# Order of the x products, the attention product and the T products on TensorE, and of two evictions on ScalarE

## What was changed

Of the eight x products of a step, four go ahead of the attention product's first piece and four stay behind it. On ScalarE the relu of piece 0 goes ahead of the first half of the output's normalisation, and the relu of piece 1 goes ahead of the copy of q (`q_out_rows`) and of the normalisation's second half. In step 0, T products 0 and 1 go from the middle of the attention's eight pieces to right behind the z products, ahead of the x products. No operation is added or left out, and no semaphore count is changed.

```diff
@@ attention() of step 0, TensorE
                         if k == 1:
                             turn_q()
-                        if k == 3:
-                            t_product(0)
-                            t_product(1)
@@ step(), TensorE
+                if at(p, 0):
+                    t_product(0)
+                    t_product(1)
+                if new:
+                    for k in range(4):
+                        wx_product(k)
                 if l0 and p > 0:
                     agg_product(0)
                 if new:
-                    for k in range(8):
+                    for k in range(4, 8):
                         wx_product(k)
@@ step(), ScalarE, steps 1 to 14
                     xw_and_att_hi()
+                    relu_tile(q, 0)
                     o_norm(0)
-                    relu_tile(q, 0)
+                    relu_tile(q, 1)
                     if new:
                         q_out_rows()
                     o_norm(1)
-                    relu_tile(q, 1)
                     if new:
                         uv_columns(r)
```

## The computation

```python
# layer 0: attention over the 512 columns of one graph x[b]
q, k = wq @ x[b], wk @ x[b]
att  = softmax(leaky(q[None, :] + k[:, None]), axis=-1)
x1   = layernorm(x + relu(adj @ (x[b] @ att.T) + bm))
# layer 1: two kernels between the 256 rows of one graph
z_l, z_g, v = x1 @ W_lang.T, x1 @ W_grav.T, x1 @ W_V.T
A_l = max(cos(z_l, z_l), 0), zero diagonal, masked by adj, rows normalised
A_g = exp(-|z_g - z_g'|^2 / (2 sigma^2)), the same
out = layernorm(x1 + ((w A_l + (1 - w) A_g) @ v) @ W_O.T)
```

## Baseline

| what | value |
|---|---|
| time, median of 3 runs | 1025.31 us (1024.17 to 1027.19) |
| profiled execution: its time, its span | 1025.82 us, 1023.7 us |
| TensorE matmul busy | 982.8 us (96%) |
| VectorE, ScalarE, GpSimd busy | 773.3 us (76%), 631.8 us (62%), 396.8 us (39%) |
| chain that ended last, by engine | PE 64%, ACT 10%, DVE 8%, issue 4%, DMA 3%, POOL 2% |
| TensorE's waits for xw_lo, in all | 2.2 us, 5 times, longest 1.1 us |
| granted TensorE clock, mean | 0.997 of full speed |

### Profiler output for the unedited kernel

How to read it: one execution, slowest core, us unless ns; L and a number is a source line. 1 busy time by engine, 2 the same in 40 slices (tenths; PEclk the granted TensorE clock), 3 DMA queues, 4 the chain that set the end, 5 groups by cost and what they waited for, 6 DMA issues and landing times.

```text
span 1023.7 us, 17374 instructions
## 1 busy us (share of the span) xinstructions
PE 982.8 (96%) x5953; PEld 593.1 (58%) x5953; DVE 773.3 (76%) x2370; ACT 631.8 (62%) x1228; POOL 396.8 (39%) x373
## 2 busy tenths in 40 slices
PE   8998999999999999999999999999999999999997
PEld 5655647456564745656475564746556474655663
DVE  5886795959778596877859687695977869597657
ACT  2766666575766657676665766656576665757423
POOL 0524443343534334353433444344253534435201
PEclk9999999999999999999999999999999999999999
DMA  7010221404133140412315041141313314132211
GB/s 267 1 42 22 66 60 63 124 20 126 43 104 83 64 124 8 123 57 84 103 63 124 1 129 58 64 124 61 85 42 105 83 63 124 55 51 83 42 42 41
DMA packets 87655, 77.31 MB, mean 76 GB/s; under 512 B 64704, under 2 KB 65552, under 8 KB 85776
## 3 DMA queue, kind: packets, MB, share of 16 engines
q1 hardware_dynamic: 86896, 76.04, 26.0%
q10 hardware_dynamic: 672, 0.17, 0.1%
HBM read 43.52 MB, written 16.95 MB: 59 GB/s over the span
## 4 chain that ended last, share of the span: by engine, by line
PE 64%; ACT 10%; DVE 8%; issue 4%; DMA 3%; POOL 2%; ACTq 0%; DVEq 0%; POOLq 0%
PE bank L306 20%; PE bank L308 20%; PE bank L307 19%; ACT z_hi L788 3%; ACT att_hi L707 3%; PE bank L538 3%; DMA ab_row<-ab_line 2%; DVE o_stat L1124 2%; POOL att_lo L1677 2%; DVE z_lo L1369 2%; ACT bank L696 1%; DVE att L1253 1%; PE bank L573 1%; ACT o L857 1%; PE bank L313 1%
## 5 line engine op out<-in xcount | busy, mean ns | idle before, releaser
L1677 POOL TENSOR_TENSOR att_lo<-att,att_hi 128x512 f16<-128x512 f32 x128 | 149.4, 1170 | 81.2 <-ACT att_hi L707 80.6
L306 PE MATMUL bank<-ht_hi,z_hi 128*128 128x256 f16 x512 | 139.5, 272 | 5.1 <-ACT y L736 5.1
L308 PE MATMUL bank<-ht_hi,z_lo 128*128 128x256 f16 x512 | 139.5, 273 | 0.0
L307 PE MATMUL bank<-ht_lo,z_hi 128*128 128x256 f16 x512 | 139.5, 273 | 0.0
L1647 POOL TENSOR_TENSOR att_lo<-h,att_hi 128x512 f16<-128x512 f32 x60 | 74.1, 1257 | 115.9 <-ACT att_hi L834 70.8
L1663 POOL TENSOR_TENSOR x_lo<-x_in,x_hi 128x1024 f16<-128x1024 f32 x28 | 59.2, 2132 | 144.7 <-ACT x_hi L830 144.7
L1369 DVE TENSOR_TENSOR z_lo<-bank,z_hi 128x512 f16<-128x512 f32 x128 | 87.5, 684 | 27.3 <-ACT z_hi L788 26.8
L788 ACT ACTIVATE z_hi<-bank 128x512 f16<-128x512 f32 x128 | 75.9, 593 | 44.3 <-PE bank L308 44.0
L306 PE MATMUL bank<-att_hi,xw_hi 128*128 128x512 f16 x224 | 85.4, 381 | 15.0 <-POOL att_lo L1677 15.0
L1253 DVE SCALAR_TENSOR_TENSOR att<-ab_row,u_col,bank 128x512 f32<-128x512 f32 x120 | 87.8, 742 | 14.4 <-ACT bank L696 11.4
L306 PE MATMUL bank<-wvo_hi,ht_hi 128*128 128x512 f16 x256 | 97.0, 379 | 0.0
(11 more groups left out here) (216 smaller groups left out, 2453.7 us busy)
## 6 DMA issues: line engine op xcount, KB each, us to landing
x_in<-in_x SPq DMA_DIRECT2D x16, 1024.0 KB, 5.2
out_y<-o SPq DMA_DIRECT2D x30, 512.0 KB, 5.4
ab_row<-ab_line SPq DMA_DIRECT2D x14, 1024.0 KB, 4.8
uv_row<-q_line SPq DMA_DIRECT2D x14, 512.0 KB, 4.4
agg_t<-in_wl SPq DMA_DIRECT2D x4, 256.0 KB, 3.7
y<-in_wg SPq DMA_DIRECT2D x1, 1024.0 KB, 9.4
o<-in_wv SPq DMA_DIRECT2D x1, 1024.0 KB, 11.6
h<-in_woT SPq DMA_DIRECT2D x1, 1024.0 KB, 13.8
```

The source lines that it names most:

```text
L306: pe.matmul(dst, ah, bh, start=(i == 0 and first), stop=False, skip_group_check=skip)
L307: pe.matmul(dst, ah, bl, start=False, stop=False, skip_group_check=skip)
L308: last = pe.matmul(dst, al, bh, start=False, stop=(i == n - 1), skip_group_check=skip)
L1677: pool.tensor_tensor(att_lo[:, n[0], n[1], :], att[:, g % 3, :], att_hi[:, n[0], n[1], :], ALU.subtract).then_inc(s["att_lo_done"], 1)
```

## Measured

The edit saved 2.5% of the run time.

The changed kernel takes 1000.06 us (median of 4 runs, 999.08 to 1001.61) against 1026.25 us (4 runs, 1024.17 to 1027.5): the ratio is 0.9748, with a 95% interval of 0.9725 to 0.9771. Its profiled execution took 1001.61 us with a span of 999.5 us at a granted TensorE clock of 0.998 of full speed, against 0.997 before.

A forecast was written before the change was run, and what follows sets the result against it. TensorE was taken to bound the kernel, waiting once or twice a step; 1.6 us a step, 21 us in 13 steps, plus 3 us in step 0, led to 1001 us, range 995 to 1010 us.

The forecast's parts named there:

- The wait for the attention matrix: Behind the last z product: 1.06 us lost; four x products fill it, about 1.0 us gained in each of 13 steps.
- a new wait of 0.1 us for the last z low part: At the fourth x product: z's low part ends at 393.27 us, TensorE would come to it at about 393.23 us.
- a smaller wait of the last x product: At the last x product, waiting for its bank: up to 0.2 us a step should go.
- One reading on the way: Fourteen waits for the attention matrix make 15.0 us, about 1.1 us each with the matmul's modelled end put back.
- The wait for the second relu: At T product 1, 13 times: 0.4 us recorded, 0.55 us by starts, goes with that relu ahead of q's copy.
- Step 0: the term that was mis-sized: Step 0's x products: two T products of 2.6 us each fit holes of about 5 us; 3 us gained.
- the filler would be missed: Step 0, where the two T products stood later: missed at most in part, leaving 3 us gained.
- The sum: Steps with x products: together 1.6 us a step, 21 us in 13 steps.
- The danger named in the forecast: DVE and ACT chain behind the relus binds the steps, step 0's attention pieces stall (5 us): 1030 us; slower 0.02.
- the chain to the attention matrix: In each step with x products: it starts from TensorE's own place and so moves with it, keeping about 1.0 us gained.

## Review

### Why the prediction was right

The forecast was 1001 us, from 995 to 1010 us, and faster; 1000.06 us came. The main cause is that TensorE, the engine that bounds this kernel, stood still at fixed places of every step and now has work there: a clear step, one of the shortest length that most steps have, fell from 59.90 to 58.23 us, with no operation made shorter. By gains, 24.3 us was forecast and 26.2 us was measured. That the two times lie within 1 us is in part luck: the kernel before took 1026.25 us here, and the forecast had started from 1025.31 us.

- **The wait for the attention matrix.** The forecast said that four x products of 2.6 us would cover a hole of 1.06 us behind the z products, at the price of a new wait of 0.1 us for the last z low part, and that a smaller wait of the last x product, up to 0.2 us, would go. All three were met: with the four x products moved ahead and nothing else changed a clear step took 58.76 us, which is 59.90 - 1.06 - 0.18 + 0.10. The 0.18 us is the last x product's wait as measured before (0.29 us behind the matmul ahead of it, where 0.11 us is usual), and in the changed kernel the new wait can be read as 0.21 us between two matmuls where 0.11 us is usual. One reading on the way was off: 15.0 us in 14 places is 1.07 us each as recorded and 1.23 us with 0.16 us of modelled end put back, not 1.1 us. The sum rests on a clear step's wait, 0.90 us recorded and 1.06 us by starts, and does not need that figure. With one x product ahead in place of four, 0.24 us of recorded wait, 0.40 us with the 0.16 us put back, was left in each clear step, which is what a hole of 1.06 us leaves when 0.66 us is filled. This part is the largest: alone it made the kernel 1.62% faster.
- **The wait for the second relu.** The forecast said that T product 1's wait of 0.55 us a step would go once the relu stands ahead of q's copy. With ScalarE's order alone changed the wait was gone in all 13 steps and a clear step took 59.37 us, 0.53 us less. In the kernel before, the relu's input was complete at 403.14 us, where piece 1's last matmul ends in the rows below, and the relu started at 408.14 us. It stood in ScalarE's list behind a copy that waited 2.07 us for TensorE's transposition of q, and behind 1.52 us of normalisation. The Trainium skill, PSUM — Partial Sum Buffer, section Engine vs sequencer instructions, calls the queues of ScalarE, VectorE and GpSimd strictly first in, first out; the trace agrees, with ScalarE idle for 2.07 us while that relu stood behind. In time this part alone gave 0.35% (0.12% to 0.57%), less than the 0.67% that 13 times 0.53 us would be; why is open.

```profile
402.76 0.38 PE L308 MATMUL bank<-att_hi,xw_lo 128*128 128x512 f16 x1
...
406.10 0.27 ACT L840 ACTIVATE q_out<-bank 8x128 f32<-8x128 f32 x1 [2.07 <-PE bank L489]
...
406.72 1.52 ACT L857 ACTIVATE o<-o,o_shift,o_rstd 128x512 f32<-128x512 f32 x2 [0.35 <-ACT q_out L840]
...
408.14 0.76 ACT L736 ACTIVATE y<-bank,bias_m,unscale_att 128x512 f32<-128x512 f32 x1
```

- **Step 0: the term that was mis-sized.** The forecast allowed 3 us, on the thought that the attention pieces would partly miss the T products that had stood between them. That the filler would be missed is the step that failed, and it made the term too small by 2.2 us. It was 5.2 us: with these T products alone moved, the stretch from the first z product to step 0's end went from 67.80 to 62.56 us, and no attention piece waited. The holes of about 5 us in step 0's x products were filled whole, by 5.2 us of work.
- **The sum.** 21 us was forecast for the steps behind step 0, and 20.7 us was measured (887.3 to 866.6 us). Thirteen clear steps would have given 13 x 1.67 = 21.7 us. The longer steps took the rest, as they stood above a clear step by 4.3 us in all before (four steps) and by 5.4 us after (five).
- **Do the parts add up?** In a clear step they do: 1.14 us from the x products moved ahead and 0.53 us from ScalarE's order make the 1.67 us of the whole change. In time the three parts alone gave 1.62%, 0.35% and 0.54%, together 2.51%, and the whole change gave 2.52%; with intervals of 0.2 to 0.3% on each part, agreement this close is chance. The danger named in the forecast, that the chain of VectorE and ScalarE would hold the steps and give the waits back elsewhere, came in one step of 13 only. With ScalarE's order alone changed, TensorE waited there 0.54 us for the row norms of layer 1 (`r_l`), and with one x product ahead in place of four 0.83 us. The changed kernel is close to it too: in the same step TensorE started on `r_l` 0.14 us late by starts, and `r_l` is done 0.05 to 0.28 us ahead of its use in all steps but one, where it was 0.59 to 1.14 us before.

The forecast took the chain to the attention matrix to move with TensorE. In the longer steps it does not, as can be read in ScalarE's start on that matrix, which waits for a broadcast row from memory. The timeline of the changed kernel, a clear step first and then a longer one:

```profile
490.61 1.30 ACT L699 ACTIVATE bank<-ab_row,v_col 128x512 f32<-128x512 f32 x2 [0.72 <-DMA ab_row<-ab_line]
...
608.71 1.30 ACT L699 ACTIVATE bank<-ab_row,v_col 128x512 f32<-128x512 f32 x2 [2.35 <-DMA ab_row<-ab_line]
...
618.28 0.28 PE L306 MATMUL bank<-wm_hi,x_hi 128*128 128x258 f16 x1 [1.16 <-DVE z_lo L1372]
```

Where the row lands 1.6 us later, the copies of z, which stand among the attention matrix's tiles in ScalarE's and VectorE's lists, come later too, and an x product waits 1.16 us for its bank. All 6 waits for z's low part (4.6 us) lie in the four steps in which that start waits over 1 us for the row (1.04 to 2.88 us); in the clear steps it waits 0.75 us at most. The change did not bring this: in the kernel before the same start waited 0.93 to 2.08 us in its four longer steps, and 0.73 us at most in the clear ones. In the longer step shown the broadcast of the row was itself issued later, 3.62 us behind the transposition of `ab_cols` against 1.96 us in the clear one. Why the row is late in some steps is open.

### What to carry to other kernels

Where the busiest engine waits at the same place of every step, look in its own list for work whose inputs have long been there, and put in front of the wait as much of it as the hole is long. Check what that work needs itself: here the banks of the z products allowed four x products for 0.1 us, while the next four need the copies of the first four. On an engine that works in order, an instruction that others wait for should not stand behind one that waits for something later; and when a filler is taken from one place to another, look whether it was missed where it stood, as it wasn't here. Look also at the waits that come next: here an engine that came 0.5 us earlier used up most of the lead that another result had on it.

### What the runs showed of the hardware

A tiny VectorE instruction became almost five times as long, with no change to its code. The `kq` instruction (4 values in each partition) took 283 to 286 ns in the kernel before, and 1314 to 1345 ns in 13 of its 28 executions in the changed one. The timeline of the kernel before, and then of the changed kernel with the GpSimd instruction beside it:

```profile
404.13 0.48 DVE L1217 TENSOR_SCALAR kq<-qk,q_max,c_a 128x4 f32<-128x4 f32 x2
...
509.90 1.53 DVE L1220 TENSOR_SCALAR kq<-qk,q_max,c_a 128x4 f32<-128x4 f32 x2
509.94 1.27 POOL L1704 TENSOR_TENSOR y<-y,x_in 128x512 f32<-128x512 f32 x1 [4.51 <-ACT y L739]
511.46 0.17 DVE L1224 TENSOR_SCALAR kqc<-kq 128x8 f32<-128x8 f32 x1
```

The pair of `kq` instructions takes 1.53 us, where it took 0.48 us before. The first of the pair is the long one, and in each of the 13 steps it ends 0.02 to 0.03 us after GpSimd's addition does. It follows the relu: with ScalarE's order changed alone the longest took 1341 ns, with the x products alone or step 0's T products alone moved 286 ns, as the earlier relu starts GpSimd's addition just then. VectorE's busy time rose with it, from 773.3 to 786.9 us, and to 784.6 us with ScalarE's order alone. A clear step shows no cost of it: with ScalarE's order alone it became shorter by the relu's whole wait, and `q_rel`, which TensorE waits for, comes ahead of `kq`. The Trainium skill, SBUF — State Buffer, section Who interferes with whom, says that a VectorE `tensor_scalar` can enter a mode that takes the port pair shared with GpSimd, when its operands meet that mode's conditions, and that whoever issues first gets the pair for its whole instruction while the other is fully blocked. The trace agrees with the length of the stall, which lasts until GpSimd's addition is over (1.34 us for one against 0.29 us). It does not show the order: by the records `kq` starts 0.02 to 0.05 us ahead of the addition, and `kq` is the one that is held. No row tells which of the two issued first or which mode the instruction ran in, so the port as the cause is not shown.
